# First attention of a six-layer chain: scores as products over 32 rows in four row groups

## What was changed

The scores of two pairs of heads are made together, in four banks. High and low parts of keys and queries lie on separate tiles; a pair has 32 rows, so one product takes 32 rows of the array, and twelve products (three passes x two pairs x two halves of the keys) make what eight products of 128 rows made. For each pass the four products lie in four different row groups and write four different banks: the second half of the keys is turned by 64 partitions, by projecting it with a weight window that is shifted by 64 columns, so that a pair's second half lies in another row group than its first. The queries are laid out twice for that. The keys are taken out of bank 4 in one instruction of 128 partitions on ACT and one on DVE, instead of two of 64 on each (their biases and the mask of the heads are laid out for it once, ahead). V has two buffers. Scores of the next two pairs wait until both exponentials of the last two are done. One more key piece is made before the first batch, and each product of the queries is made in two column groups.

```diff
-Q_BANKS, FIRST_BANKS = (2, 3, 5, 6), (4, 7)
-KEYS_AT, VALUES_AT, NEXT_KEYS_AT = (0, 2), (1, 3, 5, 7), (4, 6)
+Q_BANKS, FIRST_BANKS = (2, 3), (4, 7, 4)
+DUOS = PAIRS
+WINDOW = P + P // 2
+KEY_TURN = ((0, 1, 1), (1, 0, 0), (1, 0, 1), (1, 1, 0))
...
-        w_kv = [[sb("phase", f"w_{n}_{part_of}", [P, DC, D], F32R) for part_of in ("hi", "lo")] for n in "kv"]
-        k_stack = sb("phase", "k_stack", [P, STACKS, KEYS], F32R)
-        V = sb("phase", "V", [P, KC, D])
+        w_kv = [[sb("phase", f"w_{n}_{part_of}", [P, DC, width], F32R) for part_of in ("hi", "lo")]
+                for n, width in (("k", DC * WINDOW), ("v", D))]
+        k_part = [sb("phase", f"k_{n}", [P, DC, KEYS], F32R) for n in ("hi", "lo")]
+        V = [sb("phase", f"V{k}", [P, KC, D]) for k in range(2)]
         probs = [sb("phase", f"probs{k}", [P, KEYS]) for k in range(2)]
         probsT = [sb("phase", f"probsT{k}", [P, KC, PAIRS, P]) for k in range(DC)]
-        q_part = [sb("phase", f"q_{n}", [P, STACKS, TOK], F32R) for n in ("hi", "lo")]
-        q_stack = [sb("phase", f"q_stack_{n}", [P, STACKS, 4, S], F32R) for n in ("hi", "lo")]
+        w_k = [of[:].rearrange("p i (c n) -> p i c n", c=DC) for of in w_kv[0]]
+        heads = sb("phase", "heads", [P, 2])
+        bq = sb("phase", "bq", [P, DC])
+        bk = sb("phase", "bk", [P, 2, DC])
+        q_part = [sb("phase", f"q_{n}", [P, DC, TOK], F32R) for n in ("hi", "lo")]
+        q_heads = [sb("phase", f"q_heads_{n}", [P, 2, DC, 2, S], F32R) for n in ("hi", "lo")]
...
+        def value_at(b, v, last=False):
+            return 8 * b + (len(FIRST_BANKS) + ((1, 3, 4, 5)[v] if last else 1 + 2 * v))
+        def key_at(b, j):
+            return 8 * b + (len(FIRST_BANKS) + 2 + 2 * j)
+        def heads_at(pair, half):
+            row = PAIR_W * ((pair + 2 * half) % PAIRS)
+            return slice(row, row + PAIR_W)
...
-            def split_heads(b):
-                for g in range(STACKS):
-                    pool.wait_ge(q_lo_ready, g + 1)
-                    if not (isinstance(b, int) and b == 0):
-                        pool.wait_ge(scores_done, 8 * b + (2 * g - 6))
-                    for q, to in zip(q_part, q_stack):
+            def split_heads(b, c):
+                pool.wait_ge(q_lo_ready, c + 1)
+                if not (isinstance(b, int) and b == 0):
+                    pool.wait_ge(scores_done, 8 * b + (PAIRS * c - PAIRS))
+                half = P // 2
+                for q, to in zip(q_part, q_heads):
+                    for turned, at, out_at in ((0, slice(0, P), slice(0, P)), (1, slice(half, P), slice(0, half)), (1, slice(0, half), slice(half, P))):
                         last = nc.gpsimd.tensor_tensor(
-                            to[:, g], over(q[:, g, bass.ds(b * S, S)], 4, 1).bitcast(F32), over(part(table, TABLE, "quad"), S, 2),
-                            ALU.mult)
-                    last.then_inc(heads_ready, 1)
+                            to[out_at, turned, c], over(q[at, c, bass.ds(b * S, S)], 2, 1).bitcast(F32),
+                            over(heads[at, :], S, 2), ALU.mult)
+                        if turned and out_at.start and to is q_heads[1]:
+                            last.then_inc(heads_ready, 1)
+                            pool.wait_ge(heads_ready, DC * b + (c + 1))
+                        else:
+                            order.step(last)
...
             def key_piece(piece, c, half, bank=4):
                 act.wait_ge(proj_done, piece)
-                for g in range(2):
-                    at = slice(64 * g, 64 * g + 64)
-                    nc.scalar.activation(k_stack[at, DC * c + g, half * 512:(half + 1) * 512], pb(bank)[at, :], ACT.Identity,
-                                         bias=part(first, FIRST, "bk")[at, c:c + 1]).then_inc(k_hi_ready, 1)
+                nc.scalar.activation(k_part[0][:, c, half * 512:(half + 1) * 512], pb(bank), ACT.Identity,
+                                     bias=bk[:, half, c:c + 1]).then_inc(k_hi_ready, 1)
+            def weights1(b, i):
+                act.wait_ge(max_ready, 8 * b + (i + 1))
+                if i >= 2 or not (isinstance(b, int) and b == 0):
+                    act.wait_ge(t_done, 16 * b + 2 * (i - 1))
+                nc.scalar.activation(probs[i % 2][:], two(i % 2), ACT.Exp, bias=negmax[i % 2][:], scale=0.25,
+                                     accum_out=sums[i // PAIRS][:, i % PAIRS:i % PAIRS + 1]).then_inc(exp_done, 1)
             def batch(b, par, last):
-                for i in range(8):
-                    if i in KEYS_AT:
...
+                later_one = not (isinstance(b, int) and b == 0)
+                for d in range(DUOS):
+                    if d:
+                        second_half(b, 2 * d - 2)
+                    elif later_one:
+                        second_half(b - 1, 6)
+                    weights1(b, 2 * d)
+                    if d == 0 and not last:
+                        context_high(b + 1, 1 - par, range(1 if later_one else 0, DC))
+                    if d == DUOS - 1 and not (isinstance(b, int) and b >= B - 2):
+                        act.wait_ge(proj_done, value_at(b, 3))
+                        context_high(b + 2, par, range(1))
+                    if d:
+                        second_half(b, 2 * d - 1)
+                    elif later_one:
                         second_half(b - 1, 7)
-                    if i == 1 and not last:
-                        context_high(b + 1, 1 - par)
+                    weights1(b, 2 * d + 1)
+                    later_b, c, half = KEY_TURN[d]
+                    if not (last and later_b):
+                        key_piece(key_at(b, d), c, half)
...
             def key_piece(k_piece, c, half, bank=4):
                 cols = slice(half * 512, (half + 1) * 512)
-                for g in range(2):
-                    at, to = slice(64 * g, 64 * g + 64), slice(64 - 64 * g, 128 - 64 * g)
-                    dve.wait_ge(k_hi_ready, 2 * k_piece + (g - 1))
-                    last = nc.vector.scalar_tensor_tensor(
-                        k_stack[to, DC * c + g, cols], pb(bank)[at, :], bk[at, c:c + 1],
-                        k_stack[at, DC * c + g, cols].bitcast(F32), ALU.add, ALU.subtract)
-                last.then_inc(piece_taken, 1)
-            def value_piece(piece, b, v):
+                dve.wait_ge(k_hi_ready, k_piece)
+                nc.vector.scalar_tensor_tensor(k_part[1][:, c, cols], pb(bank), bk[:, half, c:c + 1],
+                                               k_part[0][:, c, cols].bitcast(F32), ALU.add, ALU.subtract).then_inc(piece_taken, 1)
+            def value_piece(piece, par, v):
                 dve.wait_ge(proj_done, piece)
-                if not (isinstance(b, int) and b == 0):
-                    dve.wait_ge(quarter_done, 8 * b + (v - 3))
-                nc.vector.tensor_tensor(V[:, 2 * v:2 * v + 2, :], pb(4).rearrange("p (k n) -> p k n", k=2), over(bv, 2, 1), ALU.add)\
+                nc.vector.tensor_tensor(V[par][:, 2 * v:2 * v + 2, :], pb(4).rearrange("p (k n) -> p k n", k=2), over(bv, 2, 1), ALU.add)\
                     .then_inc(piece_taken, 1)
...
+            def largest1(b, i):
+                dve.wait_ge(scores_done, 8 * b + (i + 1))
+                nc.vector.tensor_reduce(negmax_raw[i % 2][:], two(i % 2), AX.X, ALU.max, negate=True).then_inc(raw_max, 1)
+                dve.wait_ge(raw_max, 8 * b + (i + 1))
+                nc.vector.tensor_scalar(negmax[i % 2][:], negmax_raw[i % 2][:], 0.25, None, ALU.mult).then_inc(max_ready, 1)
             def batch(b, par, last, tile=None):
                 later_one = not (isinstance(b, int) and b == 0)
-                for i in range(8):
-                    dve.wait_ge(scores_done, 8 * b + (i + 1))
...
+                def norm_ahead(i):
                     if last and 1 <= i < TC:
                         dve.wait_ge(tile_added, i + 1)
                         norm_begin(2, i - 1)
                     if last and 5 <= i < TC + 4:
                         norm_tile(2, i - 5)
-            for half in range(2):
-                key_piece(half + 1, 0, half, FIRST_BANKS[half])
+                for d in range(DUOS):
+                    if d == 0 and later_one:
+                        invert_sums(b - 1, 1)
+                    if d == 2:
+                        invert_sums(b, 0)
+                    largest1(b, 2 * d)
+                    if d == DUOS - 1 and tile is not None:
+                        add_tile(tile)
+                    if d:
+                        first_half(b, 2 * d - 2)
+                    elif later_one:
+                        first_half(b - 1, 6)
+                    value_piece(value_at(b, d, last), par, d)
+                    norm_ahead(2 * d)
+                    largest1(b, 2 * d + 1)
+                    if d:
+                        first_half(b, 2 * d - 1)
+                    elif later_one:
+                        first_half(b - 1, 7)
+                    norm_ahead(2 * d + 1)
```

(164 more changed lines are left out.)

70 lines of the change are left out of this document (9 added, 61 removed).

## The program it belongs to

```python
def reference(x, ctx_1024, mask_BxSxS2_ik1, ...):   # x (8, 64, 256), ctx_1024 (8, 1024, 256)
    def _L0_xattn_ref(query, key, value, w_q, w_k, w_v, w_o, b_q, b_k, b_v, b_o):
        D_MODEL = 256
        N_HEADS = 16
        D_K = D_MODEL // N_HEADS
        B = query.shape[0]
        scale = jnp.sqrt(jnp.asarray(D_K, query.dtype))
        def split_heads(x):
            return x.reshape(B, -1, N_HEADS, D_K).transpose(0, 2, 1, 3)
        q = split_heads(query @ w_q.T + b_q)
        k = split_heads(key @ w_k.T + b_k)
        v = split_heads(value @ w_v.T + b_v)
        scores = jnp.einsum('bhqd,bhkd->bhqk', q, k) / scale
        attn = jax.nn.softmax(scores, axis=-1)
        ctx = jnp.einsum('bhqk,bhkd->bhqd', attn, v)
        ctx = ctx.transpose(0, 2, 1, 3).reshape(B, -1, D_MODEL)
        out = ctx @ w_o.T + b_o
        return out
    ...
    x = x + _L0_xattn_ref(_layernorm(x, axis=-1), ctx_1024, ctx_1024, L0_xattn_w_q, L0_xattn_w_k, L0_xattn_w_v, L0_xattn_w_o, L0_xattn_b_q, L0_xattn_b_k, L0_xattn_b_v, L0_xattn_b_o)
    x = x + _L0_attn_ref(_layernorm(x, axis=-1), L0_attn_log_dt, L0_attn_inv_w_real, L0_attn_w_imaginary, L0_attn_B, L0_attn_P, L0_attn_C, L0_attn_D)
    x = x + _L0_ffn_ref(_layernorm(x, axis=-1), L0_ffn_keys, L0_ffn_w1, L0_ffn_b1, L0_ffn_w2, L0_ffn_b2, L0_ffn_rw, L0_ffn_rb)
    x = x + _L1_xattn_ref(_layernorm(x, axis=-1), ctx_1024, ctx_1024, mask_BxSxS2_ik1, L1_xattn_gamma, L1_xattn_beta)
    x = x + _L1_attn_ref(_layernorm(x, axis=-1), L1_attn_W_in, L1_attn_W_out, L1_attn_W_sB, L1_attn_W_sC, L1_attn_W_sD1, L1_attn_W_sD2, L1_attn_conv_w, L1_attn_conv_b, L1_attn_A_param, L1_attn_D_param)
    x = x + _L1_ffn_ref(_layernorm(x, axis=-1), L1_ffn_gate_w, L1_ffn_wg, L1_ffn_wu, L1_ffn_wd, L1_ffn_sg, L1_ffn_su, L1_ffn_sd)
    return x
```

## Where the time went without the edit

| | before |
|---|---|
| median of 3 runs | 799.43 us (796.66 to 801.3) |
| profiled execution, its span | 796.6 us |
| TensorE (PE) busy | 721.2 us (91%) |
| VectorE (DVE), ScalarE (ACT), GpSimd (POOL) busy | 578.2, 422.0, 430.5 us |
| scores of the first attention: first and last product begin | 23.7, 284.8 us |
| 23.7 to 284.8 us: PE, DVE, ACT, POOL busy | 250.54, 209.80, 159.98, 125.61 us |
| DVE, one scaling of a maximum; one copy of turned probabilities; one value piece | 0.15; 0.68; 0.69 us |
| ACT, one exponential of a pair; reading the sum behind it | 1.12; 0.19 us |
| mean granted TensorE clock | 0.980 |

### One profiled run, no edit

The page is one execution under the profiler, slowest core; times in us unless marked ns, Lnnn a source line. Parts: engine busy times, 40 slices in busy tenths (PEclk is TensorE's granted clock), DMA queues, the critical chain, the costliest instruction groups (busy, mean ns, idle before and its releaser), DMA issues.

```text
span 796.6 us, 14722 instructions
## 1 busy us (share of the span) xinstructions
PE 721.2 (91%) x5270; PEld 562.1 (71%) x5270; DVE 578.2 (73%) x1208; ACT 422.0 (53%) x787; POOL 430.5 (54%) x417
## 2 busy tenths in 40 slices
PE   7899999999999997999999999998899668767887
PEld 3677777777777776999999999985463213323677
DVE  4888778787787867517777777705555799999577
ACT  3666656565665543246666666532337844442332
POOL 4636335263553611777777777557112789984130
PEclk9999999999999998899999999999999998999999
DMA  8101010110100229999989898989513900001000
GB/s 339 52 31 55 2 54 7 46 53 0 53 0 16 92 107 379 366 340 363 421 324 340 335 344 337 346 340 369 212 40 112 346 16 0 0 1 40 1 0 28
DMA packets 20953, 125.55 MB, mean 158 GB/s; under 512 B 2288, under 2 KB 6784, under 8 KB 13600
## 3 DMA queue, kind: packets, MB, share of 16 engines
q1 hardware_dynamic: 18016, 116.95, 38.8%
q0 software_dynamic: 2880, 7.87, 2.6%
HBM read 114.00 MB, written 10.81 MB: 157 GB/s over the span
## 4 chain that ended last, share of the span: by engine, by line
PE 58%; DVE 19%; issue 7%; ACT 7%; POOL 6%; DMA 2%; DVEq 0%; SPq 0%; ACTq 0%; POOLq 0%; PEldq 0%
PE banks L1902 52%; DVE banks L1780 7%; PE banks L1969 4%; DVE k_stack L1350 3%; POOL y_rows L880 2%; ACT k_stack L986 1%; DVE negmax_raw L1402 1%; DVE shown L1791 1%; ACT ctx_hi L978 1%; DMA first<-in_first 1%; DMA y_slots<-y_tile 1%; POOL rstd L624 1%; PE banks L2137 1%; DVE probsT L1374 1%; POOL s_s L662 1%
## 5 line engine op out<-in xcount | busy, mean ns | idle before, releaser
L1902 PE MATMUL banks<-xT,raw 128*128 128x128 f32 x992 | 152.0, 276 | 0.6 <-DVE xT L1608 0.6
L1902 PEld LDWEIGHTS banks<-xT,raw 128*128 128x128 f32 x992 | 135.7, 193 | 3.4 <-issue 1.2
L860 POOL TENSOR_TENSOR w_lo<-raw,w_hi 128x1024 fp32r<-128x1024 f32 x48 | 113.2, 2379 | 2.0 <-ACT w_hi L1071 1.0
L999 ACT ACTIVATE probs<-banks,negmax 128x1024 f32<-128x1024 f32 x64 | 71.4, 1116 | 58.6 <-DVE negmax L1405 57.9
L1102 ACT ACTIVATE banks<-banks,later 128x128 f32<-128x128 f32 x192 | 65.1, 339 | 53.5 <-PE banks L1902 52.1
L1402 DVE TENSOR_REDUCE negmax_raw<-banks 128x1 f32<-128x1024 f32 x64 | 78.0, 1218 | 19.3 <-PE banks L1902 19.2
L928 POOL TENSOR_TENSOR inject<-BCbc,drive 128x1024 f32<-128x1024 f32 x32 | 75.1, 2357 | 29.4 <-DVE banks L1780 13.3
L1902 PE MATMUL banks<-shown,table 128*128 128x512 f32 x128 | 66.0, 643 | 27.3 <-DVE shown L1791 20.8
L1614 DVE CAST mid_hi<-banks 128x128 fp32r<-128x128 f32 x192 | 55.4, 288 | 33.1 <-ACT banks L1102 30.8
L1780 DVE TENSOR_TENSOR_SCAN banks<-banks,inject 128x1024 f32<-128x1024 f32 x32 | 73.3, 2289 | 3.2 <-POOL inject L928 2.1
L1902 PEld LDWEIGHTS banks<-shown,table 128*128 128x128 f32 x128 | 23.2, 197 | 66.0 <-DVE shown L1791 46.9
(11 more groups left out here) (325 smaller groups left out, 1764.6 us busy)
## 6 DMA issues: line engine op xcount, KB each, us to landing
raw<-in_w SPq DMA_DIRECT2D x31, 2048.0 KB, 8.8
ctx_raw<-in_ctxT SPq DMA_DIRECT2D x8, 1024.0 KB, 4.9
ctxT<-in_ctxT SPq DMA_DIRECT2D x4, 2048.0 KB, 9.5
ctxN<-in_ctxN SPq DMA_DIRECT2D x4, 2048.0 KB, 11.2
BCbc<-bc_rows SPq DMA_DIRECT2D x5, 1024.0 KB, 13.3
x_slots<-zero SPq DMA_DIRECT2D x1, 3968.0 KB, 12.1
y_slots<-y_tile POOLq DMA_DIRECT2D x28, 128.0 KB, 6.8
wf<-in_w SPq DMA_DIRECT2D x9, 384.0 KB, 6.1
```

What stands on the lines that cost most here:

```text
L860: nc.gpsimd.tensor_tensor(w2_lo[i % WB][:, cols], raw[i % WB][:, EW // 2:][:, cols], w2_hi[i % 2][:, cols].bitcast(F32), ALU.subtract).the ...
L999: nc.scalar.activation(probs[i % 2][:], two(i % 2), ACT.Exp, bias=negmax[i % 2][:], scale=0.25, accum_out=sums[i // PAIRS][:, i % PAIRS:i ...
L1902: return nc.tensor.matmul(o, lhsT, rhs, start=start, stop=stop)
```

## A guess before measuring

TensorE bounds the first attention before; afterwards the chain over maxima and exponentials, 7.2 us against TensorE's 7.1. 8.2 - 7.2 = 1.0 us times 32, less 4, gives 28 us off: 772 us, range 758 to 789.

## On the chip

New time over old: 0.9615, so faster.

| | before | after |
|---|---|---|
| median of 4 runs | 799.85 us (796.66 to 801.3) | 768.14 us (765.63 to 768.88) |
| after over before | | 0.9615, 95% interval 0.9592 to 0.9637 |
| profiled span | 796.6 us | 767.0 us |

The account below looks back on a forecast made before the run.

Parts of the forecast that it names:

- TensorE sets the pace before the change: First attention: TensorE is busy for 25.59 of 26 us, DVE for 20.82, ACT for 17.53, so TensorE limits.
- Twelve products in 0.9 us instead of eight in 2.0: Scores of two pairs: with four row groups side by side, 0.7 us, or 0.9 with loss; TensorE loses 1.1.
- The chain over two maxima and exponentials (7.2 us), not TensorE (7.1), sets the pace afterwards: First attention, per two pairs: listed work makes 6.3 us, about 7.2 with semaphores and key pieces in DVE's queue.
- One of two key instructions falls away on DVE and ACT: Key pieces in the first attention: DVE loses 0.75 us and ACT 0.68 us per piece.
- The size, 28 us: First attention: 8.2 - 7.2 = 1.0 us, times 32 = 32, less 4 for late key pieces and the start.
- The lost double buffering: Scores: all four banks fill at once, so the next scores wait for both exponentials; no separate size given.
- The way to be slower, 2.8 us for twelve products without overlap, 825 us: Scores: products of different row groups do not overlap, 2.8 us against 2.0; about 825 us; slower by over 0.5% 0.09.

## Looking back

### Why the prediction was right in its outcome, and where a step of it missed

The main cause: four products over 32 rows in four different row groups and four banks run side by side. With them the kernel takes 768.1 us, 31.7 less than before; with the same twelve products all in one row group it took 863.7 us. With five more products of 128 rows ahead of each twelve, so that TensorE had its old time per step and all else of the change was kept, it took 808.8 us. A step is two pairs of heads; 24 of them, in the six middle batches, are compared.

- **TensorE sets the pace before the change: right.** In the six middle batches it was busy for 197.9 of 204.4 us.
- **Twelve products in 0.9 us instead of eight in 2.0: right.** They take 0.90 us; TensorE's busy time fell by 1.04 us per two pairs of heads, where 1.1 was forecast. The prediction took the effect of packing from products in four column groups, 0.04 us each against 0.14 for full ones; these are busy times, in which records overlap. By the distance of starts they are 0.036 and 0.11 us (16 in 120.67 to 121.24, 8 in 121.24 to 122.09), three times and not three and a half. The Trainium skill, page "TensorE: Matmul & The Clock Gate", section "Measured speedup vs the span model", has 3.07 times for four tiles of 32 rows and 512 columns; here twelve products took 2.95 us in one row group and 0.90 in four, 3.3 times.
- **The chain over two maxima and exponentials (7.2 us), not TensorE (7.1), sets the pace afterwards: wrong.** The step takes 7.25 us, and TensorE is busy for 172.9 of 174.0 us. With three more small instructions on DVE behind each maximum, 0.38 us per step more in that chain, the step grew by 0.04 us (769.0 us in all); with a third of the products that make the values left out, 0.48 us of TensorE's work per step, it fell by 0.37 (756.7 us). So the chain needs 6.88 us or less. It was added up with 0.9 us for semaphores and key pieces on top of 6.3; at most 0.6 of that is there. The number came out all the same by luck, since the two stood so close.
- **One of two key instructions falls away on DVE and ACT: seen, but given no place in the sum.** It is the condition for some half of the gain. With each key piece taken out of bank 4 in two halves of 64 partitions again the kernel took 785.3 us, 17 us more (13 between the profiled executions): the step was 7.78 us, TensorE idle for 8.0 us of the 24 steps, waiting for bank 4 behind DVE. With TensorE's old load, by the five products more, the step was 8.5 us whether the keys were taken out whole or in halves (808.8 and 810.5 us). The two parts therefore do not add: the relief of DVE and ACT alone gains nothing, TensorE's lighter load alone 12 to 14 us, both together 32. The Trainium skill, page "TensorEngine Tiling (Array Packing)", section "PSUM Bottleneck", says that after such a packing the copies out of PSUM may become the limit. Here they did with the halves, for those 17 us, and not with whole key pieces, where TensorE is busy for 172.9 of 174.0 us.
- **The size, 28 us against 31.7 measured: near, by two errors that cancel.** The prediction took the step before as 8.2 us, the mean over all eight batches, gave 1.0 us to each of 32 steps and took 4 off for late key pieces and the start. The first batch and the end are shorter, though (29.9 us for the first batch, 34.1 for each of the six in the middle): the steps in the middle took 8.52 us and gave back 1.27, so 24 of them make 30.4 us, 6.4 more than forecast. The other eight steps, which were to give 8 less 4 us, gave nothing: the two ends became 2.3 us longer (0.3 and 2.0), 6.3 less than forecast. Together that is 28.1 us; 1.5 more between the two profiled executions came behind the first attention, and the rest up to 31.7 is the distance of the medians from them, both of the size of the scatter. In the first batch TensorE had less to do (busy for 24.9 us instead of 26.6) but waited 3.9 us for the exponentials, and took 30.5 us (23.43 to 53.92).
- **The lost double buffering:** with TensorE as loaded as before, it cost nothing in the middle (8.52 us per step both times, TensorE never idle). It shows in part in the first batch, where no older work fills the wait for the exponentials: with that load the batch took 33.0 us against 29.9, with 3.6 us of such waits (the kernel before waited 3.3 us for keys instead) and TensorE busy for 28.5 us against 26.6. What it costs was not measured alone, since the order of the work changed with it.
- **The way to be slower, 2.8 us for twelve products without overlap, 825 us:** where all lie in one row group they take 2.95 us, near the price, but the kernel took 863.7 us, as the clock fell as well. The 825 us were 799 and 32 times 0.8, with nothing in them for the double buffering that the sentence names.

What stays open is how much of the 17 us comes from ACT and how much from DVE; each was not undone alone. Nor were the second buffer of V and the new order of the work: with TensorE's old load they gain nothing, but whether the lighter load would need them, no run shows.

### What to carry to other kernels

Products with few rows gain nothing by being small: here one over 32 rows took 0.24 us on the mean where all lay in one row group, where one over 128 rows took 0.23. Only when products in other row groups, writing other banks, stand right behind them do four cost one. Such a cut shows only down to the next path through the same step, so shorten the copies out of PSUM with it (an instruction over 128 partitions costs what one over 64 does, 689 and 681 ns on ACT, 750 ns for both on DVE), and take the length of the step from the middle of the loop, not from its whole span.

### What the runs showed of the hardware that was not expected

The granted clock fell though TensorE had no gap. This was in the run with all twelve products in one row group, measured once. In one step the stretch of the products itself had a clock of 1.00 (2.95 us), the 3.5 us behind it 0.53, and the next 4 us 1.00 again; in the step after it the clock fell already within the products, and in nine of the 24 middle steps not at all. Over 60 to 220 us the mean was 0.89, with TensorE busy for 159.9 of 160 us, where it is 1.00 in the changed kernel, busy for 159.4. In the two kernels the same turns and value pieces follow the scores; what differs is that the twelve used a quarter of the rows for 2.95 us, or all of them for 0.90 us. What in this lowers the clock, no run shows. After the fall two value products stand 0.21 us apart, and 0.12 once the clock is back. Of the 96 us between the two kernels some 66 are the products' own time and some 30 the slow clock; the kernel before the change, whose clock is 1.00 in the middle batches, had no such loss for the packing to win back.
